# Mixture of experts on one core: where the weights are split into high and low parts, and which operand of the down product is stationary

**Profiler page.** One profiled execution on the slowest core, in us unless ns is written; L12 is line 12 of the kernel. 1 busy time (PEld: TensorE's weight loads), 2 busy tenths in 40 slices (PEclk: granted clock), 3 DMA queues, 4 the chain that ended last, 5 costly groups with the idle time before them and its releaser, 6 DMA issues. The chain is left out here.

```text
span 1825.4 us, 31894 instructions
## 1 busy us (share of the span) xinstructions
PE 1478.5 (81%) x9766; PEld 1311.0 (72%) x9767; DVE 1347.0 (74%) x3329; ACT 852.6 (47%) x2279; POOL 732.4 (40%) x598
## 2 busy tenths in 40 slices
PE   2869999999999999868988886898950579966780
PEld 1657888888888888768878866788840579966780
DVE  5469999999999999568888855878761465576643
ACT  1336666666666656435656643333310246533340
POOL 2034444444444444214343335444417740054306
PEclk9989999999999999957777776767755679987895
DMA  9411010101011010020000000000004431121114
GB/s 326 125 38 34 26 32 26 32 27 32 26 29 29 26 32 27 4 80 1 1 0 0 0 1 1 1 1 0 1 0 184 147 103 34 46 92 46 35 35 138
DMA packets 51956, 82.97 MB, mean 45 GB/s; under 512 B 7040, under 2 KB 36800, under 8 KB 49856
## 3 DMA queue, kind: packets, MB, share of 16 engines
q1 hardware_dynamic: 31888, 41.34, 7.4%
q0 software_dynamic: 5376, 25.17, 4.0%
q10 hardware_dynamic: 14640, 15.82, 2.5%
HBM read 54.72 MB, written 27.59 MB: 45 GB/s over the span
## 5 line engine op out<-in xcount | busy, mean ns | idle before, releaser
L370 POOL TENSOR_TENSOR a_K<-a_r 128x512 f32<-128x512 f32 x128 | 174.8, 1366 | 239.6 <-DVE a_r L446 239.6
L1917 DVE CAST e_dh<-e_mid 128x256 fp32r<-128x256 f32 x168 | 82.3, 490 | 111.3 <-ACT e_mid L1872 111.3
L27 PE MATMUL a_psK<-a_xh,wkh 128*128 128x256 f32 x512 | 159.0, 311 | 1.4 <-DVE a_xl L427 1.4
L27 PE MATMUL e_ps<-e_xh,e_w1h 128*128 128x256 f32 x336 | 102.0, 303 | 64.9 <-ACT e_mid L1872 60.7
L29 PE MATMUL a_psK<-a_xh,wkl 128*128 128x256 f32 x512 | 145.9, 285 | 0.0
L28 PE MATMUL a_psK<-a_xl,wkh 128*128 128x256 f32 x512 | 145.6, 284 | 0.0
L633 PE MATMUL a_psS<-a_K,a_Q 128*128 128x289 f32 x512 | 138.2, 411 | 1.9 <-POOL a_K L370 1.9
L1872 ACT ACTIVATE e_mid<-e_ps,e_be 128x256 f32<-128x256 f32 x168 | 78.1, 475 | 108.4 <-DVE e_dl L1919 99.2
L922 DVE SCALAR_TENSOR_TENSOR m_acc<-m_pad,m_cols,m_acc 128x128 f32<-128x128 f32 x288 | 111.3, 457 | 19.0 <-ACT m_pad L1077 19.0
L412 DVE SCALAR_TENSOR_TENSOR a_cen<-a_C,a_mv,gb 128x256 f32<-128x256 f32 x128 | 119.3, 973 | 0.0
L27 PEld LDWEIGHTS e_ps<-e_xh,e_w1h 128*128 128x128 f32 x336 | 67.3, 200 | 70.9 <-ACT e_mid L1872 64.2
(11 more groups left out here) (311 smaller groups left out, 4951.5 us busy)
## 6 DMA issues: line engine op xcount, KB each, us to landing
a_C<-in_ctx SPq DMA_DIRECT2D x64, 256.0 KB, 2.6
e_w<-in_e_w POOLq DMA_DIRECT2D x16, 1024.0 KB, 5.3
token_rows<-zero ACTq DMA_DIRECT2D x1, 6400.0 KB, 25.0
expert_rows<-zero ACTq DMA_DIRECT2D x1, 6400.0 KB, 44.9
expert_rows<-e_yr SPq DMA_DIRECT2D x23, 256.0 KB, 2.2
e_xs<-token_rows SPq DMA_DIRECT2D x22, 256.0 KB
a_xt<-tail_values SPq DMA_DIRECT2D x64, 33.0 KB
X<-in_x SPq DMA_DIRECT2D x4, 512.0 KB, 7.7
```

Source lines behind the costliest of these rows:

```text
L27: eng.matmul(out, a[0], b[0], start=start, stop=False)
L370: pool.tensor_tensor(K[j % 2][:, 2 * G:2 * G + 2, 0:256], r1[G][:, :, :], r2[G][:, :, :], ALU.add).then_inc(s["keys"], 1)
L1917: dve.tensor_copy(dh[:, f, :], mid[f % 2][:, :]).then_inc(s["hi"], 1)
```

**Starting point.**

- median of three executions: 1826.65 us
- the profiled execution's span: 1825.4 us
- TensorE busy, matmuls: 1478.5 us, 9766
- VectorE busy: 1347.0 us
- ScalarE busy: 852.6 us
- GpSimd busy: 732.4 us
- weight splits on GpSimd, four forms x 7: 114.5 us

**Reference program.**

```python
flat = h.reshape(-1, D)                       # 2048 tokens, D = 256
top_v, top_i = jax.lax.top_k(flat @ gate_W + gate_b, 2)
w = jax.nn.softmax(top_v, axis=-1)
...
for e in range(NUM_EXPERTS):                  # 8
    mid = jax.nn.gelu(flat @ exp_W1[e] + exp_b1[e], approximate=False)   # 256 -> 1024
    y_e = mid @ exp_W2[e] + exp_b2[e]                                    # 1024 -> 256
    out = out + w_full[:, e:e + 1] * y_e
```

**Modification.** The two halves of W1 and of W2 of the next expert become four pieces of 128x1024. At the end of every unit but those of the last expert ScalarE writes the four high parts and VectorE the four low parts, anew in each unit, and TensorE waits for all of them at the start of the next unit. GpSimd only issues loads. The high part of every odd slice of the hidden rows is written by a second gelu on ScalarE rather than by a VectorE cast. In the down product the gelu rows are stationary and W2 moves, so rows come out untransposed; VectorE adds the bias, which is now laid out in full, as it copies them out. In the layouts `e_b` is replaced by `e_b1` and `e_b2`.

```diff
-        bs = sb("bs", [P, E, FT + 2])
-        be = [sb(f"be{i}", [P, FT + 2]) for i in range(2)]
+        b1 = sb("b1", [P, E, FT])
+        b2 = sb("b2", [P, E, D])
+        be = [sb(f"be{i}", [P, FT]) for i in range(2)]
         ln2 = sb("ln2", [P, 2, 2])
         ident = sb("ident", [P, P])
-        tick = sb("tick", [P, 6])
-        nought = sb("nought", [P, 1])
+        tick = sb("tick", [P, 8])
+        nought = sb("nought", [P, E - 1])
...
-        yT = sb("yT", [P, 2, UT])
         yr = sb("yr", [P, 2, D])
         ps1 = [pb(f"ps1{i}") for i in range(4)]
-        ps2, psX, psR = pb("ps2"), pb("psX"), pb("psR")
-        s = {n: sem("e_" + n) for n in ("c_in", "be", "w1h", "w2h", "w1l", "w2l", "x_in", "turned", "xf", "xh", "xl",
-                                        "up", "gelu", "hi", "lo", "unit_hid", "down", "yT", "yturned", "yrow", "stored",
+        psX, psY = pb("psX"), pb("psY")
...
+        def pieces(p):
+
+            for raw, hi, lo in ((w1[p], w1h[p], w1l[p]), (w2[p], w2h[p], w2l[p])):
+                n = raw.shape[1] // 2
+                for k in range(2):
+                    c = slice(n * k, n * k + n)
+                    yield raw[:, c, :], hi[:, c, :], lo[:, c, :]
...
-            for e in range(E):
-                p = e % 2
-                for i in range(2):
-                    if e:
-                        pool.wait_ge(w_in[i][p], 16 * (e // 2 + 1))
-                        if i == 0 and e >= 2:
-                            pool.wait_ge(s["down"], entry(pool, e) + 1)
-
-                        pool.tensor_tensor(highs[i][p][:, :, :], raws[i][p][:, :, :],
-                                           nought[:, :].unsqueeze(2).to_broadcast(list(raws[i][p].shape)),
-                                           ALU.add).then_inc(s[("w1h", "w2h")[i]], 1)
-                        low_part(pool, i, e, p)
-                    if e < E - 2:
-                        pool.wait_ge(s[("w1l", "w2l")[i]], e + 1)
-                        load(pool, i, e + 2, p)
+            for e in range(E - 2):
+                pool.wait_ge(s["w_lo"], entry(pool, e + 1) * 4 + 4)
+                pool.tensor_tensor(nought[:, e + 1:e + 2], nought[:, 0:1], nought[:, 0:1], ALU.add)
+                load(e + 2, e % 2)
...
+            def high_parts(loads, p, parts):
+
+                for i, (raw, hi, _) in enumerate(pieces(p)):
+                    if i in parts:
+                        act.wait_ge(w_in[i // 2][p], 16 * loads)
+                        act.activation(hi, raw, ACT.Copy).then_inc(s["w_hi"], 1)
+
+            def unit(u, p, loads):
+                act.activation(tick[:, 7:8], tick[:, 6:7], ACT.Gelu)
+                for f in range(FT):
+                    act.wait_ge(s["up"], 8 * u + f + 1)
+                    if f < 2:
+                        act.wait_ge(s["unit_hid"], u + 1)
+                    else:
+                        act.wait_ge(s["lo"], 8 * u + f - 1)
+                    act.activation(mid[f % 2][:, :], ps1[f % 4][:, 0:UT], ACT.Gelu, bias=be[p][:, f:f + 1]).then_inc(s["gelu"], 1)
+                    if f % 2:
+                        act.activation(dh[:, f, :], ps1[f % 4][:, 0:UT], ACT.Gelu, bias=be[p][:, f:f + 1]).then_inc(s["hi_odd"], 1)
+                if loads is not None:
+                    act.wait_ge(s["w_lo"], 4 * u + 4)
+                    high_parts(loads, 1 - p, (0, 1))
+                turn_out(u + 1)
+                if loads is not None:
+                    high_parts(loads, 1 - p, (2, 3))
...
-                    act.wait_ge(s["down"], u + 2)
-                    act.wait_ge(s["yturned"], u + 1)
-                    for k in range(2):
-                        act.activation(yT[:, k, :], ps2[:, UT * k:UT * k + UT], ACT.Identity,
-                                       bias=be[p][:, FT + k:FT + k + 1]).then_inc(s["yT"], 1)
+                    unit(u, p, None if last else i + 1 + p)
...
+            def low_parts(done, p, parts):
+                for i, (raw, hi, lo) in enumerate(pieces(p)):
+                    if i in parts:
+                        dve.wait_ge(s["w_hi"], done + i + 1)
+                        dve.tensor_tensor(lo, raw, hi.bitcast(F32), ALU.subtract).then_inc(s["w_lo"], 1)
...
-            def row_out(u):
-                dve.wait_ge(s["yturned"], u + 1)
+            def row_out(u, e):
+                dve.wait_ge(s["down"], u + 1)
                 dve.wait_ge(s["stored"], 16 * (u + 1))
-                dve.tensor_copy(yr[:, :, :], psR[:, :].rearrange("p (j d) -> p j d", j=2)).then_inc(s["yrow"], 1)
-
-            def expert(e, p, first, end):
+                dve.tensor_tensor(yr[:, :, :], psY[:, :].rearrange("p (j d) -> p j d", j=2),
+                                  b2[:, bass.ds(e, 1), :].to_broadcast([P, 2, D]), ALU.add).then_inc(s["yrow"], 1)
+
+            def unit(u, e, p, ahead):
+                for f in range(FT):
+                    dve.wait_ge(s["gelu"], 8 * u + f + 1)
+                    if f % 2 == 0:
+                        dve.tensor_copy(dh[:, f, :], mid[f % 2][:, :]).then_inc(s["hi_even"], 1)
+                        dve.wait_ge(s["hi_even"], 4 * u + f // 2 + 1)
+                    else:
+                        dve.wait_ge(s["hi_odd"], 4 * u + f // 2 + 1)
+                    dve.tensor_tensor(dl[:, f, :], mid[f % 2][:, :], dh[:, f, :].bitcast(F32), ALU.subtract).then_inc(s["lo"], 1)
+                dve.wait_ge(s["lo"], 8 * u + 8)
+                dve.memset(tick[:, 5:6], 0.0).then_inc(s["unit_hid"], 1)
+                if ahead:
+                    low_parts(4 * u + 4, 1 - p, (0, 1))
+                x_low(u + 1)
+                if ahead:
+                    low_parts(4 * u + 4, 1 - p, (2, 3))
+                row_out(u, e)
...
-            def turn_back(u):
-
+            def unit(u, p):
+                pe.wait_ge(s["w_lo"], 4 * u + 4)
+                pe.wait_ge(s["xl"], u + 1)
+                pe.wait_ge(s["unit_hid"], u + 1)
+                for f in range(FT):
+                    if f >= 4:
+                        pe.wait_ge(s["gelu"], 8 * u + f - 3)
+                        if f % 2:
+                            pe.wait_ge(s["hi_odd"], 4 * u + f // 2 - 1)
+                    for k in range(2):
+                        t = mm3(pe, ps1[f % 4][:, 0:UT], (w1h[p][:, k, f * P:(f + 1) * P], w1l[p][:, k, f * P:(f + 1) * P]),
+                                (xh[:, k, :], xl[:, k, :]), k == 0, k == 1)
+                    t.then_inc(s["up"], 1)
+                turn(u + 1)
                 pe.wait_ge(s["yrow"], u + 1)
-                for j in range(2):
-                    for k in range(2):
-                        t = pe.transpose(psR[:, D * j + P * k:D * j + P * k + P], yT[:, k, j * P:(j + 1) * P], ident[:, :])
-                t.then_inc(s["yturned"], 1)
-
-            def expert(e, p, first, end):
+                for f in range(FT):
+                    pe.wait_ge(s["lo"], 8 * u + f + 1)
+                    for j in range(2):
+                        c = slice(j * P, j * P + P)
+                        out = psY[:, D * j:D * j + D]
+                        pe.matmul(out, dh[:, f, c], w2h[p][:, f, :], start=(f == 0 and j == 0), stop=False, skip_group_check=True)
+                        pe.matmul(out, dh[:, f, c], w2l[p][:, f, :], start=False, stop=False, skip_group_check=True)
+                        t = pe.matmul(out, dl[:, f, c], w2h[p][:, f, :], start=False, stop=(f == FT - 1), skip_group_check=True)
+                t.then_inc(s["down"], 1)
+
+            def expert(e, p, i, first, end):
                 with pe.Fori(first, end) as u:
-                    pe.wait_ge(s["w1l"], e + 1)
-                    pe.wait_ge(s["xl"], u + 1)
-                    pe.wait_ge(s["unit_hid"], u + 1)
-                    for f in range(FT):
-                        if f >= 4:
-                            pe.wait_ge(s["gelu"], 8 * u + f - 3)
-                        for k in range(2):
-                            t = mm3(pe, ps1[f % 4][:, 0:UT], (w1h[p][:, k, f * P:(f + 1) * P], w1l[p][:, k, f * P:(f + 1) * P]),
-                                    (xh[:, k, :], xl[:, k, :]), k == 0, k == 1)
-                        t.then_inc(s["up"], 1)
-                    turn_back(u)
-                    turn(u + 1)
-                    pe.wait_ge(s["w2l"], e + 1)
-                    for f in range(FT):
-                        pe.wait_ge(s["lo"], 8 * u + f + 1)
-                        for k in range(2):
-                            a = (w2h[p][:, f, k * P:(k + 1) * P], w2l[p][:, f, k * P:(k + 1) * P])
-                            out = ps2[:, UT * k:UT * k + UT]
-                            start = f == 0 and k == 0
-                            pe.matmul(out, a[0], dh[:, f, :], start=start, stop=False, skip_group_check=True)
-                            pe.matmul(out, a[0], dl[:, f, :], start=False, stop=False, skip_group_check=True)
```

(120 more changed lines are left out.)

**Outcome.** The kernel now needs 2.6% less time.

The changed kernel takes 1780.97 us (median of four executions, 1777.55 to 1787.13) beside 1826.49 us: a ratio of 0.9744, 95% interval 0.9722 to 0.9767, some 46 us faster. In the profiled executions the span falls from 1825.4 to 1779.0 us, by 46.4 us.

A forecast was written before the change was run, and what follows sets the result against it. Each split unit was bound by its chain of gelus, copies and subtractions, 14.2 us plus 0.9 for the clock; 18.5 such units and 2.5 at 12.2 us made 310 us for 341, hence 1796 us, 1774 to 1826 in 8 of 10.

The forecast's parts named there:

- Where GpSimd splits, VectorE stalls, the gelus wait and TensorE starves: Expert stage, kernel before: a 0.42 us VectorE subtraction takes 4.68 us beside GpSimd's 4.51, the next gelu waits 5.81 us.
- The new chain of a unit: Each unit with splits: twelve gelus 7.1 us, two copies 2.0, x out 1.65, two copies 2.0, last subtraction 1.4: about 14.2 us.
- TensorE then idles at each unit's end: End of each unit with splits: TensorE, done at 11.8 us, idles some 2.4 us until the chain ends.
- 0.9 us a unit for the clock that falls in these gaps: Units with splits: 0.9 us added for TensorE's clock falling in some gaps at unit ends, giving 15.1 us a unit.
- 18.5 units with a split and 2.5 without: Of the expert stage's 21 units, about 18.5 at 15.1 us and 2.5 without a split at 12.2 us.
- The sum: Expert stage: 310 us in place of 341, a gain of 31 us; kernel forecast at 1796 us.
- The other side: Gap halves the clock every unit: up product 10.2 us, not 5.6; unit 18.9; kernel near 1860 us; slower given 0.13.
- Four transposes and two bias writes less: Each unit: these go, the matmuls stay 96, about 11.8 us of TensorE work with the remaining transposes.

**Why the prediction was right, and which terms were off.**

The main cause of the gain is that GpSimd's weight splits held VectorE up, and no longer run. In the kernel before, 60.7 of the 64.9 us that TensorE idled ahead of its up products ended with a gelu, and 99.2 of the 108.4 us that gelus waited ended with a VectorE subtraction. With the split moved to ScalarE and VectorE, and the old down product, bias and casts kept, the kernel took 1784.4 us, against 1781.0 for the whole change and 1826.8 for the kernel before. With scratch work of the old size on GpSimd, awaited by nobody, the changed kernel took 1879.4 us: seven sets of 16.4 us lengthened the expert stage from 295.3 to 396.4 us, 14.4 us a set.

- *Where GpSimd splits, VectorE stalls, the gelus wait and TensorE starves.* Right. The mean 128x256 subtraction fell from 0.673 to 0.425 us when the splits left GpSimd. It isn't a slower rate but a hold: held instructions end with GpSimd's, 8.42 us for two that else take 0.90. The Trainium skill, page "SBUF — State Buffer", section "Who interferes with whom", says that the two engines share a pair of ports which one instruction holds for its whole length, and that a VectorE instruction with at most one SBUF input, outside the modes that use two ports, does not contend. The traces agree: a bias addition that read PSUM and one SBUF tile took 0.69 us inside a GpSimd operation of 3.59 us. Whether the cast, which has one SBUF input and was held for 1.47 us there, ran in a mode that uses two ports, no run here shows.
- *The new chain of a unit: gelus 7.1 us, copies 1.0 each, subtractions 1.2 each, together 14.2.* Right. In one undisturbed unit the gelus were done 6.9 us after its first matmul, two copies took 1.9, x out 1.6, two copies 1.9, the last subtraction 1.5, and TensorE started 0.2 us later: 13.99 us.
- *TensorE then idles at each unit's end.* Right in kind: 1.85 us measured (37.0 us in 20 units), 2.4 forecast.
- *0.9 us a unit for the clock that falls in these gaps.* This is the term that was mis-sized. The granted clock was 0.97 over the stage. It fell after 3 of the 20 gaps, and these three units took 15.4 us each beside 13.98 of an undisturbed one: 4.3 us in all, 0.2 us a unit. The term took about 17 us off the forecast gain, where 4 would have done. The prediction took the 0.9 from no row.
- *18.5 units with a split and 2.5 without.* Off too: 20 and 1. At about 2 us a unit, that is 3 us the other way.
- *The sum: 310 us in place of 341, 1796 us.* The stage took 295.3 us, 15 less. The clock's term was 12 us too long and the chain 4 (0.2 us in each of 20 units), the count of split units 3 us too short; the first unit, at 13.3 us, was another 0.6 us shorter.
- *The other side, the clock halved in every unit and the kernel near 1860 us.* It did not come; 17 of the 20 gaps passed at full clock. (The unit of 18.9 us forecast for it adds up to 18.8.)
- *Four transposes and two bias writes less, about 11.8 us of TensorE work.* The work was 11.89 us, measured without splits in the units, but it isn't what sets a unit, so the new down product and gelus showed no gain on top of the move: with the turning back and the casts kept, units averaged 14.03 us, as against 14.06. That equality is in part luck: those units took 13.5 us where undisturbed, and lost the half microsecond again mostly by 11.0 us of waits for rows. Only beside GpSimd's splits did the new down product and gelus pay: alone they gave 1805.7 us, 21 us less than before, a gain that the move of the splits contains.

The added work is not free either. With no splits in the units the kernel took 1729.7 us, so the change won 46 of the 92 us by which the old stage exceeded the 249.6 us of that kernel, and its own splits cost the other 46.

**What to carry to other kernels.**

Work put on GpSimd "for nothing" is paid by VectorE where its instructions read and write SBUF: look for instructions of one form with very different durations that end when GpSimd's do, and price the sharing with scratch work that nobody waits for. Work moved to the busy engines may even be repeated needlessly and still win, as long as it fits beside the down product; here 2.3 us a unit stuck out. Gains of two parts of a change need not add up: measure each alone before crediting either. And equal times of two kernels are no proof that a part does nothing: compare their undisturbed units as well.

**What the runs showed that was not expected.**

- Repeated TensorE gaps of about 1.8 us every 14 us left the clock at 0.97 on average over 296 us, with three falls to half, where I had expected falls in many of them. Before the change, stalls as long as 4.7 us at 1598 to 1602 us ended with the clock at 0.50.
- A scratch set of 16.4 us on GpSimd delayed the units by 14.4 us, nearly its whole length, though VectorE's own work in a unit is about 10 us (213.85 us busy over 21 units).
